# A fused graph and mixture-of-experts kernel: scaling on ScalarE, eps on GpSimd, VectorE steps reordered, token blocks of 10 and 22

**Profile.** One profiled execution on the slowest core, in us unless ns is written; L12 is line 12 of the kernel. 1 busy time (PEld: TensorE's weight loads), 2 busy tenths in 40 slices (PEclk: granted clock), 3 DMA queues, 4 the chain that ended last, 5 costly groups with the idle time before them and its releaser, 6 DMA issues.

```text
span 879.4 us, 20073 instructions
## 1 busy us (share of the span) xinstructions
PE 716.2 (81%) x4334; PEld 577.5 (66%) x4335; DVE 552.8 (63%) x2673; ACT 444.1 (50%) x1105; POOL 539.2 (61%) x715
## 2 busy tenths in 40 slices
PE   5899988888888887776827977787499999999930
PEld 4788876776777776565515755565377787777830
DVE  4778852788888899976475444344245555666534
ACT  3567674656557665543413534343255555555520
POOL 6999961666655564488875777777734444444420
PEclk9999986999999999996867999999899999999985
DMA  6997524597766646310112322222212222333337
GB/s 170 299 288 242 174 97 127 158 203 175 176 150 166 161 126 161 74 49 29 48 47 70 83 71 72 72 73 76 62 37 58 58 57 87 114 92 102 101 120 252
DMA packets 115123, 105.02 MB, mean 119 GB/s; under 512 B 13399, under 2 KB 97627, under 8 KB 115064
## 3 DMA queue, kind: packets, MB, share of 16 engines
q1 hardware_dynamic: 103608, 84.61, 35.7%
q0 software_dynamic: 8736, 17.15, 6.0%
q10 hardware_dynamic: 2720, 2.62, 0.9%
HBM read 63.76 MB, written 41.61 MB: 120 GB/s over the span
## 4 chain that ended last, share of the span: by engine, by line
POOL 35%; PE 31%; issue 18%; DVE 8%; DMA 5%; ACT 2%; SPq 0%; ACTq 0%; POOLq 0%; DVEq 0%
PE PS L1549 9%; POOL slots_dram L647 8%; PE PS L1571 7%; PE PS L1572 7%; POOL z L640 5%; PE PS L1563 4%; POOL q L574 3%; POOL xx L587 3%; POOL rstd L629 3%; POOL y_dram L673 3%; POOL q L620 2%; DMA y_dram<-W2b,scatter_i 2%; POOL xb L611 2%; POOL rstd L592 2%; POOL xbeta L615 2%
## 5 line engine op out<-in xcount | busy, mean ns | idle before, releaser
L673 POOL DMA_INDIRECT y_dram<-W2b,scatter_i x144 | 144.8, 1006 | 138.6 <-ACT W2b L849 123.0
L1271 DVE SCALAR_TENSOR_TENSOR xb<-PS,W2b 128x341 f32<-128x341 f32 x144 | 82.7, 574 | 157.2 <-ACT W2b L841 154.1
L1549 PEld LDWEIGHTS PS<-w2T,yb 128*128 128x128 f32 (+1 forms) x864 | 112.5, 192 | 72.0 <-issue 65.8
L647 POOL DMA_INDIRECT slots_dram<-rows_sb,slot_i x128 | 126.0, 985 | 39.6 <-issue 37.4
L1549 PE MATMUL PS<-w2T,yb 128*128 (+1 forms) x864 | 126.0, 282 | 26.0 <-ACT yb L855 25.7
L841 ACT ACTIVATE W2b<-PS,W2b 128x341 f32<-128x341 f32 x144 | 78.8, 547 | 101.8 <-PE PS L1572 101.4
L1571 PE MATMUL PS<-w1T,W2b 128*128 x288 | 109.0, 460 | 0.0
L1572 PE MATMUL PS<-w3T,W2b 128*128 x288 | 108.5, 459 | 0.0
L849 ACT ACTIVATE W2b<-PS,gate 128x128 f32<-128x128 f32 x144 | 53.1, 368 | 102.7 <-DMA y_dram<-W2b,scatter_i 53.3
L1449 PE MATMUL PS<-W2b,gT 128*128 128x128 f32 x512 | 67.2, 286 | 19.8 <-DVE yb L1220 16.6
L1449 PEld LDWEIGHTS PS<-W2b,gT 128*128 128x128 f32 x512 | 61.9, 197 | 26.6 <-issue 21.7
(11 more groups left out here) (265 smaller groups left out, 1604.3 us busy)
## 6 DMA issues: line engine op xcount, KB each, us to landing
W2b<-slots_dram SPq DMA_DIRECT2D x144, 66.5 KB
W1b<-in_L_ffn_W SPq DMA_DIRECT2D x72, 128.0 KB, 2.4
AJ<-in_adj SPq DMA_DIRECT2D x32, 256.0 KB, 4.0
adjT_dram<-AT SPq DMA_DIRECT2D x32, 256.0 KB, 3.8
W2b<-W_dram SPq DMA_DIRECT2D x64, 128.0 KB, 2.4
AT<-adjT_dram SPq DMA_DIRECT2D x32, 256.0 KB, 3.4
slots_dram<-pad_row SPq DMA_DIRECT2D x8, 731.5 KB, 7.0
rows_sb<-in_x SPq DMA_DIRECT2D x32, 128.0 KB, 4.0
```

The source lines that it names most:

```text
L647: gp.indirect_dma_start(slots_dram, bass.IndirectOffsetOnAxis(ap=slot_i[:, j, k:k + 1].bitcast(mybir.dt.uint32), axis=0), rows_sb[:, j], N ...
L673: gp.indirect_dma_start(y_dram, bass.IndirectOffsetOnAxis(ap=scatter_i[:, m:m + 1].bitcast(mybir.dt.uint32), axis=0), YS[:, v], None, boun ...
L1271: dve.scalar_tensor_tensor(hh[:, v % 2, 0:H], ps[3 + v % 2][:, 0:H], XS[:, v, D + 4:D + 5], sg[:, v % 2], ALU.mult, ALU.mult).then_inc(e_h ...
L1549: last = pe.matmul(ps[6 + v % 2][:, 0:D], hhT[0:h, v % 2, c], w2T[0:h, bass.ds(e_of_y, 1), c].rearrange("p o d -> p (o d)"), start=(c == 0 ...
```

**Timings so far.**

| | us |
|---|---|
| kernel before, median of 3 (lowest to highest) | 880.83 (880.39 to 883.68) |
| the profiled execution's own time | 881.16 |
| its span in the profile | 879.4 |
| stage two, first expert matmul to last pow on GpSimd | 143 to 442 |
| stage three, first group to last answer scattered | 465 to 847 |

**Task.**

```python
x = x + L0_gnn(layernorm(x), adj, ...)      # stage one
x = x + L0_ffn(layernorm(x), ...)           # stage two, image-routed experts
x = x + L1_gnn(layernorm(x), adj, ...)      # stage two, same loop, some ticks later
x = x + L1_ffn(layernorm(x), ...)           # stage three, token-routed experts
...
def L0_ffn(x, ...):                         # 2 of 8 experts for each image
    out = sum over 2 experts of w * (gelu(x @ W1 + b1) @ W2 + b2)
    return layer_norm(out + x, gamma, beta)
def L1_gnn(x, adj, W_t, b_t, W_h, theta):
    norm = (sum(adj, -1) + 1e-6) ** -0.5
    f_hom = norm * (adj @ (norm * (x @ theta)));  f_het = x @ W_h
    gate = sigmoid(x @ W_t + b_t)
    return elu(gate * f_hom + (1 - gate) * f_het)
def L1_ffn(x, router_w, w1, w2, w3):        # 2 of 8 experts for each token
    gates, experts = normalised top 2 of softmax(x @ router_w.T)
    return sum over 2 experts of gate * ((silu(x @ w1.T) * (x @ w3.T)) @ w2.T)
```

**Patch.** In stage two the layer norm of the expert layer's sum is no longer one VectorE operation per tile (times `rstd`, times gamma): ScalarE multiplies the rows by `rstd` (`scaled`), and one VectorE operation over both tiles multiplies by gamma. Both additions of eps move from VectorE to GpSimd, right before the `pow` that uses them. VectorE's steps of the graph sublayer (the gate, the mix, the `min` and the `max`) move behind the statistics of the rows, between the steps of the weighted sum. GpSimd's `with_beta` moves behind `pow_of_sum`. The first block has 10 images and the second 22, before 12 and 20; the number of groups stays 144, now 48 and 96. The dispatch of the first block starts two ticks earlier, with one tile in each tick while the expert layer still runs, and spreads the rest over the ticks left.

```diff
--- before.py
+++ after.py
@@ -77,7 +77,7 @@
     HC = -(-H // P)
     HL = H - (HC - 1) * P
     BLOCKS = 2
-    FIRST = 12
+    FIRST = 10
     of_b = [(0, FIRST), (FIRST, B)]
     NTB = [(end - start) * T for start, end in of_b]
     NGB = [n * K + E for n in NTB]
...
@@ -375,6 +375,17 @@
 
             n = t - B - 2
             return range(max(n * 3, 0), min(n * 3 + 3, 2 * E)) if n >= 0 else ()
+
+        def dispatched_at(t):
+
+            early = max(B + L_SUM - ROUTED, 0)
+            if t < ROUTED:
+                return ()
+            if t < ROUTED + early:
+                return (t - ROUTED,)
+            n, left = t - ROUTED - early, NTB[0] - early
+            ticks = TICKS - ROUTED - early
+            return range(early + n * left // ticks, early + (n + 1) * left // ticks)
 
         def stats_at(t):
 
@@ -616,21 +627,24 @@
 
             def pow_of_sum(n):
                 v = n % 4
+                gp.wait_ge(f_st, (n + 1) * 2 * T)
+                gp.tensor_scalar(q[:, v, 0], mv[:, v, :, 1:2].rearrange("p t o -> p (t o)"), LN_EPS, None, ALU.add).then_inc(f_q, 1)
                 gp.wait_ge(f_q, n + 1)
                 gp.tensor_tensor(q[:, v, 0], q[:, v, 0], minus_half[:, 0:T], ALU.pow).then_inc(f_pow, 1)
 
             def pow_of_rows(t):
 
                 second, third = stats_at(t)
+                if second:
+                    gp.wait_ge(c_st, (second[-1] + 1) * 2 * T)
+                if third:
+                    gp.wait_ge(c_st3, (third[-1] + 1) * 2 * T)
+                at = second + [B + m for m in third]
+                slot, first, n = t % 4, 0 if second else 1, len(at)
+                several = rstd[:, at[0]:at[-1] + 1:max(at[-1] - at[0], 1)]
+                gp.tensor_scalar(several, mvc[:, slot, first:first + n, :, 1:2].rearrange("p k t o -> p k (t o)"), LN_EPS, None, ALU.add).then_inc(c_q, 1)
                 gp.wait_ge(c_q, stats_before[t + 1])
-                at = second + [B + m for m in third]
-                if len(at) == 2:
-                    both = rstd[:, at[0]:at[1] + 1:at[1] - at[0]]
-                    gp.tensor_tensor(both, both, minus_half[:, 0:2 * T].rearrange("p (a t) -> p a t", t=T), ALU.pow).then_inc(c_pow, 1)
-                else:
-                    for i in at:
-                        last = gp.tensor_tensor(rstd[:, i], rstd[:, i], minus_half[:, 0:T], ALU.pow)
-                    last.then_inc(c_pow, 1)
+                gp.tensor_tensor(several, several, minus_half[:, 0:n * T].rearrange("p (a t) -> p a t", t=T), ALU.pow).then_inc(c_pow, 1)
 
             def normalise(t, k):
                 gp.wait_ge(c_pow, stats_before[t + 1])
@@ -650,18 +664,17 @@
             for t in range(TICKS):
                 if 0 <= t - L_SUM < B:
                     with_b2(t - L_SUM)
-                    with_beta(t - L_SUM)
                 if any(stats_at(t)):
                     pow_of_rows(t)
                 if 0 <= t - L_X2 < B:
                     normalise(t, t - L_X2)
                 if 0 <= t - L_SUM < B:
                     pow_of_sum(t - L_SUM)
+                    with_beta(t - L_SUM)
                 if t == ROUTED:
                     gp.wait_ge(d_pad[0], PADS[0] * 16)
-                if t >= ROUTED:
-                    for j in range((t - ROUTED) * NTB[0] // (TICKS - ROUTED), (t - ROUTED + 1) * NTB[0] // (TICKS - ROUTED)):
-                        dispatch(j)
+                for j in dispatched_at(t):
+                    dispatch(j)
             gp.wait_ge(d_pad[1], PADS[1] * 16)
 
 
@@ -764,6 +777,12 @@
                     last = act.activation(xb[:, n % 4, t], X[:, n * T + t], ACT.Identity, scale=rstd1[:, one], bias=bias1[:, one])
                 last.then_inc(f_xn, 1)
 
+            def scaled(n):
+                act.wait_ge(f_pow, n + 1)
+                for t in range(T):
+                    last = act.activation(yb[:, n % 2, t], yb[:, n % 2, t], ACT.Copy, scale=q[:, n % 4, 0, t:t + 1])
+                last.then_inc(f_n, 1)
+
             def gelu(n):
                 reused(act, f_y, n, 2)
                 for k in range(K):
@@ -822,6 +841,9 @@
                     act.activation(cols[:, 2:2 + E], ps[7][:, 3 * D:3 * D + E], ACT.Copy).then_inc(c_wc, 1)
                 if t < B:
                     gelu(t)
+                if 0 <= t - L_SUM < B:
+                    scaled(t - L_SUM)
+                if t < B:
                     norm_rows(t)
                 for first, count in exp_at.get(t, []):
                     exp_of(first, count)
@@ -1160,10 +1182,8 @@
                     dve.tensor_tensor(tokens(X, j), tokens(X, j), mn[:, j % NM], ALU.add).then_inc(x3_rdy, 1)
                 if second:
 
-                    dve.wait_ge(f_pow, k + 1)
-                    for i in range(T):
-                        last = dve.scalar_tensor_tensor(yb[:, w, i], yb[:, w, i], q[:, k % 4, 0, i:i + 1], fgam[:], ALU.mult, ALU.mult)
-                    last.then_inc(f_gm, 1)
+                    dve.wait_ge(f_n, k + 1)
+                    dve.tensor_tensor(yb[:, w], yb[:, w], fgam[:].unsqueeze(1).to_broadcast([P, T, D]), ALU.mult).then_inc(f_gm, 1)
                 if mixed:
 
                     dve.wait_ge(c_hom, m + 1)
@@ -1179,10 +1199,6 @@
                     held(x3_rdy, j + 1, 1 + at)
                     for i in range(T):
                         dve.bn_stats(stc[:, slot % 2, 1 + at, i], X[:, j * T + i]).then_inc(c_st3, 1)
-                if mixed:
-
-                    dve.wait_ge(c_o, m * 3 + 1)
-                    dve.scalar_tensor_tensor(dd[:, o], th[:, m % 3], 1.0, dd[:, o], ALU.add, ALU.mult).then_inc(c_o, 1)
                 if second:
                     held(x2_rdy, k + 1, 5)
                     for i in range(T):
@@ -1191,46 +1207,39 @@
                     held(c_st3, j * 2 * T + (1 - at) * T, 3 + at)
                     for i in range(T):
                         dve.bn_aggr(mvc[:, slot, 1 + at, i], stc[:, slot % 2, 1 + at, i]).then_inc(c_st3, 1)
-                if mixed:
-                    dve.wait_ge(c_o, m * 3 + 2)
-                    dve.scalar_tensor_tensor(oo[:, o], dd[:, o], 0.5, het[:, m % 4], ALU.mult, ALU.add).then_inc(c_o, 1)
                 if second:
                     held(c_st, k * 2 * T + T, 6)
                     for i in range(T):
                         dve.bn_aggr(mvc[:, slot, 0, i], stc[:, slot % 2, 0, i]).then_inc(c_st, 1)
-                if second or third:
-                    if second:
-                        dve.wait_ge(c_st, (k + 1) * 2 * T)
-                    if third:
-                        dve.wait_ge(c_st3, (third[-1] + 1) * 2 * T)
-                    at = ([k] if second else []) + [B + j for j in third]
-                    first = 0 if second else 1
-                    for c, i in enumerate(at):
-                        last = dve.tensor_scalar(rstd[:, i], mvc[:, slot, first + c, :, 1:2].rearrange("p t o -> p (t o)"), LN_EPS, None, ALU.add)
-                    last.then_inc(c_q, 1)
                 if summed:
                     dve.wait_ge(f_xb, n + 1)
                     dve.wait_ge(f_y, n + 1)
                     dve.scalar_tensor_tensor(yb[:, v], py[:, 0], wk[:, n, 0:1], xb[:, n % 4], ALU.mult, ALU.add).then_inc(f_sum, 1)
                 if mixed:
-                    dve.wait_ge(c_o, m * 3 + 3)
-                    dve.tensor_scalar(mn[:, m % NM], oo[:, o], 0.0, None, ALU.min).then_inc(c_mn, 1)
+
+                    dve.wait_ge(c_o, m * 3 + 1)
+                    dve.scalar_tensor_tensor(dd[:, o], th[:, m % 3], 1.0, dd[:, o], ALU.add, ALU.mult).then_inc(c_o, 1)
                 if summed:
                     dve.wait_ge(f_sum, n * 2 + 1)
                     dve.scalar_tensor_tensor(yb[:, v], py[:, 1], wk[:, n, 1:2], yb[:, v], ALU.mult, ALU.add).then_inc(f_sum, 1)
                 if mixed:
-                    dve.scalar_tensor_tensor(tokens(X, m), oo[:, o], 0.0, tokens(X, m), ALU.max, ALU.add).then_inc(c_t2, 1)
-                if t == ROUTING + 4:
-                    route_ranks(0)
+                    dve.wait_ge(c_o, m * 3 + 2)
+                    dve.scalar_tensor_tensor(oo[:, o], dd[:, o], 0.5, het[:, m % 4], ALU.mult, ALU.add).then_inc(c_o, 1)
                 if summed:
                     held(f_sum, n * 2 + 2)
                     for i in range(T):
                         dve.bn_stats(st[:, v, i], yb[:, v, i]).then_inc(f_st, 1)
+                if mixed:
+                    dve.wait_ge(c_o, m * 3 + 3)
+                    dve.tensor_scalar(mn[:, m % NM], oo[:, o], 0.0, None, ALU.min).then_inc(c_mn, 1)
+                if summed:
                     held(f_st, n * 2 * T + T)
                     for i in range(T):
                         dve.bn_aggr(mv[:, n % 4, i], st[:, v, i]).then_inc(f_st, 1)
-                    dve.wait_ge(f_st, (n + 1) * 2 * T)
-                    dve.tensor_scalar(q[:, n % 4, 0], var_of(mv[:, n % 4]), LN_EPS, None, ALU.add).then_inc(f_q, 1)
+                if mixed:
```

(5 more changed lines are left out.)

**Effect.** Run time went up by 2.9%.

The changed kernel takes 908.68 us (median of 4, 905.83 to 910.89), the kernel before 882.25 us beside it: 1.0287 times as long, 95% interval 1.0229 to 1.0345. The span of the profiled execution grew from 879.4 to 904.1 us.

| us from the span's start | before | after | added in this stretch |
|---|---|---|---|
| VectorE has the slots of the second block | 462.5 | 470.5 | +8.0 |
| GpSimd starts the last scatter of that block's tiles | 631.8 | 636.9 | -2.9 |
| GpSimd starts the scatter of the last answers | 846.8 | 869.4 | +17.5 |
| end | 879.4 | 904.1 | +2.1 |

The account below looks back on a forecast made before the run. The prediction took a GpSimd-VectorE loop of 7.88 us to bound stage two's middle ticks, and in stage three GpSimd's scatters, then TensorE's groups. Its terms, 881 - 7 + 20, gave 894 us, shaded to 891, range 868 to 906.

Parts of the forecast that it names:

- The groups behind the dispatch: Stage three: TensorE has 96 groups left in place of 88, at 2.28 us each, 18 us more.
- the longer final sums: End of the kernel: the final sums have one more double image, about 2 us more.
- The stretch of the 136 scatters: Stage three's first block phase: stays bound by GpSimd, its scatters 136 as before, so no change.
- The wait for the exponential: Stage two, every fourth tick: ScalarE's exponential comes after the pow, VectorE starts some 3 us later; five ticks, 15 us lost.
- The gain of ordinary ticks: Stage two's loop of 7.88 us: about 2 us leaves VectorE; some 0.5 us saved a tick, 12 us over 24.
- The dispatch: Late stage two: thinner, smaller dispatch frees GpSimd of 8 scatters at 1.25 us; with the earlier start, 10 us saved.
- The sum: Whole kernel: stage two about 7 us earlier, 20 us more after it; 881 - 7 + 20 = 894, shaded to 891.
- The counter-case: Stage two: exponential hides in late ticks, VectorE gives 1 us a tick; 28 us earlier, kernel 872 us; faster given 0.24.

**Why the prediction had the direction and missed the size.**

**Main cause.** The kernel became 2.9% slower (908.7 us against 882.3) for two reasons. The split into blocks of 10 and 22 images leaves TensorE 96 groups where it had 88 once the last tile is dispatched, and TensorE is busy throughout there: 17.5 us more in that stretch. In the kernel before, that split alone cost 1.65% (897.9 us against 884.7 beside it). And in every fourth tick of stage two VectorE waits for an exponential that ScalarE takes only behind its new scaling: six ticks (a tick is the time from one normalisation on GpSimd to the next) of 11.1 to 11.3 us among ones of about 8.2. With the exponential put ahead of the scaling alone the changed kernel took 897.1 us, with the blocks of 12 and 20 put back alone 902.5. With both undone it took 887.1 us, 1.0027 times the kernel before. So in the changed kernel the wait is worth 11.6 to 15.5 us and the split 6.1 to 10.0, by which of the two is undone first. The split comes to less than its 17.5 us because with 12 images the changed dispatch leaves more scatters for the last ticks: from the last normalisation to the scatter of the last tile it took 227.0 us, with 10 images 216.1.

**The groups behind the dispatch: right.** The prediction took 88 groups to 96 at 2.28 us, 18 us more, since GpSimd's scatters up to the last dispatched tile stay 136; the trace has 17.5 us. It gave the longer final sums 2 us; the trace has 2.1. The stretch of the 136 scatters, which it left unchanged, took 166.4 us against 169.3.

**The wait for the exponential: right.** It was put at some 3 us in each of five ticks, 15 us. The trace has six such ticks, each 2.9 us longer than its neighbours; putting the exponential ahead gave 15.1 us of stage two's ticks back, and 11.6 us of the kernel.

**The gain of ordinary ticks: the step that failed.** An ordinary tick is a loop of GpSimd's pow and normalisation, then VectorE's work, then the next pow. The prediction took 2 us off VectorE's part of it, put 1.3 us in on GpSimd and ScalarE (its own terms leave 0.7; it counted 0.5 us saved a tick), and so came to 12 us over 24 ticks. Ordinary ticks went the other way, from 7.9 to about 8.2 us. The prediction had priced each operation at its length in the old order, or alone. These are two of them, in the timeline of the kernel before:

```profile
285.83 1.58 POOL L640 TENSOR_SCALAR z<-rows_sb,mvc,rstd 128x128 f32<-128x128 f32 x2
...
290.03 0.41 DVE L1177 TENSOR_TENSOR rows_sb<-yb,xbeta 128x256 f32<-128x256 f32 x1
```

In a tick of 8.35 us in the changed kernel GpSimd's part grew by 1.1 us (3.42 to 4.56), not 0.4: the two additions take 0.23 us each, near the estimate, and 0.3 with the gap behind them, the pow of the rows went from 1.02 to 1.19 us and the normalisation of two tiles from 1.58 to 1.91. VectorE's part shrank by 1.4 us (4.5 to 3.1), not 2, because its residual (the second of these rows) took 0.96 us in place of 0.41, starting 0.05 us behind a GpSimd operation. In the next tick it started first and took 0.41; VectorE's part was 2.5 us there, the 2 us less that had been forecast, and the tick still took 7.75. So GpSimd's longer part and ScalarE's 0.7 us eat the saving, and where the residual comes second the tick is longer than before. That the pow and the normalisation are longer because other VectorE operations now run beside them is likely, but no run shows it. Moving the scaling back to VectorE left most ordinary ticks at 8.0 to 8.3 us and GpSimd's part at 4.6; VectorE's was then 3.6, about what ScalarE and VectorE had taken together (3.8).

With the exponential put ahead, and so the long ticks gone, the 12 intervals from the 8th normalisation to the 20th took 98.5 us against 95.2 before: 0.3 us lost a tick where 0.5 saved had been forecast. Over the 24 intervals from the 3rd to the 27th (the ticks of the first block's routing are among them, and some are shorter) it was 194.1 against 193.1: no gain where 12 us were forecast.

**The dispatch: partly right.** 10 us were given to a smaller and earlier dispatch. With the exponential ahead the last five intervals between normalisations took 42.4 us against 49.2 before, some 7 us saved there. The smaller block is not what saves them: with the exponential ahead and 12 images they took 42.6. In the kernel before, a first block of 10 images alone took 1.0 us off the ticks. Behind the last normalisation nothing was saved: the second block's slots come 49.7 us later, and 49.6 before. VectorE has to route the second block first, and it starts that behind GpSimd's last pow, which came 27.4 us behind the last normalisation (28.4 before). In the kernel before with a first block of 10 images GpSimd stood 14.3 us for that routing.

**The sum.** For stage two the terms were 12 us saved, 15 lost and 10 saved, so 7 us earlier; measured were 1 lost, 15 lost and 7 saved up to the last normalisation, and the second block's slots 8 us later. Of the 15 us between the two, 13 are the ordinary ticks and some 3 the dispatch; the ticks also began 1.5 us earlier than before. The terms had summed to 894 us and were shaded to 891 for no stated reason; 908.7 were measured, past the upper bound of 906. The counter-case, an exponential hidden in ticks that are late anyway, did not come about: VectorE stood up to 5.7 us for it.

**What to carry to other kernels.**

An operation moved onto an engine that runs in program order brings a wait with it, and everything behind it on that engine now waits too: look at what the engine does next, and who waits for that (a wait moved ahead of a rare 2.3 us job cost 2.9 us each time, and reordering two calls gave it back). Where work is split into a first part that hides a transfer and a second that runs behind it, price what is left behind the last transfer at the pace of that stage before counting what the first part saves; the saving can end in a wait for something else. Durations of operations in a loop belong to the order they were read in: two operations that were apart before may stand beside each other after (here one of 0.41 us then took 0.96).

**What the runs showed of the hardware.**

The same VectorE operation takes 0.41 or 0.96 us, depending on a GpSimd operation beside it. At 300.95 us of the changed kernel the residual (line 1197) starts 0.05 us after GpSimd's `xb` (line 622, 0.72 us) and takes 0.96. One tick later it starts first, in the timeline of the kernel after:

```profile
309.24 0.41 DVE L1197 TENSOR_TENSOR rows_sb<-yb,xbeta 128x256 f32<-128x256 f32 x1
309.26 0.99 POOL L622 TENSOR_TENSOR xb<-xb,b2b 128x256 f32<-128x256 f32 x1 [1.03 <-ACT xb L777]
```

Now VectorE takes 0.41 and GpSimd 0.99. Whichever starts second is longer: the residual by 0.55 us, with 0.67 of `xb` left, and `xb` by 0.27, with 0.39 of the residual left. The Trainium skill, page "SBUF — State Buffer", section "SBUF: two separate sides", says that a VectorE operation with two inputs in SBUF and a GpSimd operation that reads SBUF share a port pair as an exclusive lock, so that the one that starts first holds it for its whole instruction; these two ticks agree with that, save that the second is some 0.12 us less late than a full wait would make it. In the kernel before the residual was never longer than 0.43 us.

The exponential costs ScalarE a table load of 1.28 us, and GELU another (1.28 us, at 285.34) when it comes back, but the exponential starts at 282.71, right behind its load's end at 282.70. The Trainium skill, page "ScalarE: Activation LUTs", section "What ACT_TABLE_LOAD costs", gives a load of about 1283 ns and a drain of about 1380 ns with it; the load agrees, the drain does not show behind these loads.
